# Constant rows spread by transfers, diagonal products over 128 rows, and another form of filler products

## The chip, the cores and the metric

The kernel runs on one core of one Trainium2 chip. The metric is device time in microseconds (us), the median of several runs; lower is better.

## The reference

A layer of a transformer over x of shape (16, 512, 128), in fp32: `x = x + LN(attention(LN(x)))`, then `x = x + LN(moe(LN(x)))`. What the change touches is the attention (16 heads of 8 elements, rope, a causal mask) and the order of the last batch's work:

```python
q = split_heads(x @ Wq + bq); k = split_heads(x @ Wk + bk); v = split_heads(x @ Wv + bv)
q = apply_rope(q, cos, sin); k = apply_rope(k, cos, sin)
att = jnp.einsum('bhqd,bhkd->bhqk', q, k) * (1.0 / math.sqrt(HS))
att = jnp.where(causal[None, None, :, :], att, jnp.float32(-10000000000.0))
att = jax.nn.softmax(att, axis=-1)
y = jnp.einsum('bhqk,bhkd->bhqd', att, v)
...
logits = xf @ gate_w + gate_b
scores = jax.nn.softmax(logits.astype(jnp.float32), axis=-1)
top_vals, top_idx = jax.lax.top_k(scores, TOPK)
```

The mixture has 16 experts, two for each token, and a shared expert for all.

## The kernel before, in words

**Tiling.** A batch is 512 tokens, four tiles of 128. For each batch: statistics and normalisation of x (VectorE `stats`, POOL `rstd` and `normal`), transposes `X`, projections `Q` and `V`, rope (`cos` on VectorE, `sin` and `R` on POOL), transposes `T`, and a split of q and k into three bf16 parts (ScalarE `T` and `second`, VectorE's subtraction in `T`, POOL `third`). SP writes the parts to DRAM (line 707) and reads them back as rows (`shuffle`, lines 625 to 639): 72 rows of `q4` and `k4` are all products of parts (3 x 3 x 8), 24 rows to a transfer, 8 source rows each read three times or from three parts. There are two such buffers, for even and odd batches, in one tile `qk4` of 128 partitions, with 16 heads of 512 bf16 elements for each side.

**Two passes.** Pass one (`p`, lines 1554 to 1568) computes the scores, and VectorE takes the maximum of each row (line 1324). The causal mask of a diagonal tile is made inside the product: rows 75 to 117 (`MROWS` = 118) hold a staircase, the same for each head, whose products push what lies ahead of the token down. Rows 72 to 74 hold ones on the side of k, and on that of q zeros in pass one and the negative maxima in pass two (`s`, lines 1514 to 1528, 75 rows). Then exp on ScalarE (line 978), masks on POOL, the products with v (`v`), the heads' transposes and normalisation, and the output projection (`Y`, `W`).

**The staircase.** POOL makes two tiles of 128 x 128 (`stair`, lines 803 to 815). Four copies (steps `stairs0` to `stairs3`) lay them over all heads of the two buffers, on partitions 64 to 127, 8192 elements each: `stairs0` and `stairs2` on VectorE (line 1232), `stairs1` and `stairs3` on ScalarE (line 1045). Rows 64 to 74 are overwritten later: SP waits for the copies (lines 682 and 683), fills the rows of ones with a transfer (line 685, once for each buffer) and then issues the shuffle. TensorE waits for `rows_filled` ahead of the first product of pass two (line 1518).

**Order.** Each engine runs through a list that is written out by hand: `START` (line 106) ahead of the first batch, `ORDER` for each batch, with steps of several batches interleaved, and `DRAIN` (line 113) behind the last one. A step's name is followed by the offset of its batch. In `START` VectorE has statistics of batch 0, `stairs0`, the bias and rope of batch 0, `stairs2`, statistics of batch 1, its part of the split of batch 0, in this order. POOL has `rstd` and `normal` of batch 1 ahead of `third` of batch 0. SP's queue is one list as well (`body`, lines 641 to 708): xt of batch 1, parts of batch 0, xt of batch 2, ones, first and second half of the shuffle of batch 0, parts of batch 1, and so on. Ahead of the loop stand the loads of the weights and the transfer of the blank rows (line 615).

**Fillers.** `kept_busy` (line 1441) issues products of 512 columns whose results nobody reads: 12 at the start, and in `DRAIN` 22 (`fill22`), 3 and 4, and others at the experts. `fill22` stands behind the up-projections `U2` of batch 14, while VectorE and POOL normalise the last batch; behind it come the transposes `rX` (line 1572), the gate `rL` (line 1579), the shared expert's products `D` (line 1511), `fill3` and the ranking `K` (line 1468).

Behind the batches lie the experts (144 blocks of 128 rows) and the sum for each token.

Of the kernel before, what the change touches and what calls it, by code (L numbers as in the profile page):

```python
# [6 lines left out]
F32 = mybir.dt.float32  # L7
# [7 lines left out]
P = 128  # L15
NT = 4
NH, HS = 16, 8
# [5 lines left out]
STAIR = 3  # L23
MROWS = SROWS + -(-P // STAIR)
HALF_ROWS = 64
AHEAD, APART = 2.0 ** 34, 2.0 ** 46
TOPK = 2
# [36 lines left out]
def wait(eng, sem, value):  # L64
# [41 lines left out]
START = (  # L106
# [76 lines left out]
def program(nc, x, Wq, bq, Wk, bk, Wv, bv, Wp, bp, gate_w, gate_b, w1, b1, w3, b3, w2, b2,  # L183
# [17 lines left out]
    with ctx:  # L201
# [30 lines left out]
        zero_row = sb("zero_row", [NPART, T], BF16)  # L232
        share = sb("share", [P, P], BF16)
        bp_rows = sb("bp_rows", [P, P], BF16)
        bp_part = sb("bp_part", [P, P], BF16)
# [58 lines left out]
        rows_filled = sem("rows_filled")  # L294
        k_stairs = sem("k_stairs")
        q_stairs = sem("q_stairs")
        x_in = sem("x_in")
# [50 lines left out]
        N_SHUFFLE = (2 * NPART + 1) * 16  # L348
        N_STAIR = 6
        N_W = 10 * 16  # L350
        x_v = x.rearrange("b (t p) c -> b p t c", p=P)
# [244 lines left out]
        def _(sp):  # L596
# [28 lines left out]
            def shuffle(b, e, half):  # L625
# [13 lines left out]
                sp.dma_start(q4[e][ROWS:SROWS, hs_, :], free_ap(zero_row[:], [[0, NH // 2], [1, T]])).then_inc(shuffled[e][half], 16)  # L639

            def body(i):
                e = i % 2
# [10 lines left out]
                if i > -4 and exists(i, 4):  # L653

                    wait(sp, xn_ready, i + 4)
                    apart(sp)
                    sp.dma_start(xt[:], x_v[i + 4]).then_inc(x_in, 16)
                if exists(i, 0):
                    maxima_in(i, e, 1)
# [17 lines left out]
                if exists(i, 2):  # L677

                    wait(sp, p2_scores, i * P2_N * NG + P2_N * NG // 2)
                    apart(sp)  # L680
                    if i < 0:
                        sp.wait_ge(k_stairs, i + 3)
                        sp.wait_ge(q_stairs, i + 3)
                        wait(sp, rows_filled, 16 * (i + 2))
                        sp.dma_start(k4[e][ROWS:SROWS, :, :], free_ap(onesb[0:NPART, :], [[0, NH * NT], [1, P]])).then_inc(rows_filled, 16)
                    sp.wait_ge(parts_out, 16 * (i + 3))
                    shuffle(i + 2, e, 0)
# [91 lines left out]
        def _(pool):  # L779
# [3 lines left out]
            nc.gpsimd.memset(share[:], 1.0 / 32).then_inc(ident0, 1)  # L783
            pool.wait_ge(ident0, 8)
            nc.gpsimd.iota(blank[:], pattern=[[TOPK * P, 2 * SPARE + ROW]], base=(TS - TOPK * (P + 1)) * P, channel_multiplier=TOPK,
# [174 lines left out]
        def _(act):  # L960

            act.wait_ge(ident_ready, N_IDENT + N_STAIR)
            def body(i):
                for step in steps_at(i, B):
# [57 lines left out]
                    elif step.what == "W":  # L1022
                        act.wait_ge(projected, b + 1)
                        wait(act, x1_out, 16 * b)
                        wait(act, r_centred, b)
                        nc.scalar.activation(z[:], unit[:, 0, :].rearrange("p (t c) -> p t c", t=NT),
                                             ACT.Copy).then_inc(z_biased, 1)
                    elif step.what == "V":
                        act.wait_ge(v_made, b + 1)
                        if b == 0:  # L1030
                            act.wait_ge(filled, 4)
                        wait(act, pv_done, (b - 1) * NG * NT)
                        nc.scalar.activation(free_ap(vext[e][:, 0, 0, :], [[NH * 32, NT], [32, NH], [1, HS]]),
                                             free_ap(unit[:, 0, :], [[P, NT], [HS, NH], [1, HS]]), ACT.Copy).then_inc(v_ready, 1)
                    elif step.what == "X":
                        act.wait_ge(x_transposed, b + 1)
                        wait(act, v_made, b - 2)
                        wait(act, qk_made, b - 2)
                        nc.scalar.activation(xnT[b % 3][:], unit[:, 0, :], ACT.Copy).then_inc(xnT_ready, 1)
                    elif step.what == "T":  # L1040
                        act.wait_ge(qk_transposed, b + 1)
                        wait(act, parts_out, 16 * b)
                        nc.scalar.activation(parts[:, :, 0, :], unit[:], ACT.Copy).then_inc(part1_ready, 1)
                    elif step.what == "stairs" and n % 2 == 1:
                        nc.scalar.activation(free_ap(qk4[HALF_ROWS:P, n - 1, 0, :], [[P, NH * NT], [1, P]]),
                                             free_ap(stairs[HALF_ROWS:P, 0, :], [[0, NH * NT], [1, P]]), ACT.Copy).then_inc(q_stairs, 1)
                    elif step.what == "second":
                        act.wait_ge(rest_ready, b + 1)
                        nc.scalar.activation(parts[:, :, 1, :], rest[:], ACT.Copy).then_inc(part2_ready, 1)
# [40 lines left out]
        def _(dve):  # L1090
# [128 lines left out]
            def body(i):  # L1219
                for step in steps_at(i, B):  # L1220
# [6 lines left out]
                    if step.what == "splits":  # L1227
                        splits()
                    elif step.what == "stairs" and n % 2 == 0:
                        if n == 0:  # L1230
                            dve.wait_ge(ident_ready, N_IDENT + N_STAIR)
                        nc.vector.tensor_copy(free_ap(qk4[HALF_ROWS:P, n + 1, 0, :], [[P, NH * NT], [1, P]]),
                                              free_ap(stairs[HALF_ROWS:P, 1, :], [[0, NH * NT], [1, P]])).then_inc(k_stairs, 1)
                    elif step.what == "fold":
# [202 lines left out]
        def _(pe):  # L1437
# [3 lines left out]
            def kept_busy(count):  # L1441

                for _ in range(count):
                    nc.tensor.matmul(heads_ps[:], onesb[:], free_ap(onesb[:], [[0, NT], [1, P]]), start=True, stop=True)

            kept_busy(FIRST_FILL)

            def body(i):
                for step in steps_at(i, B):
# [23 lines left out]
                    elif step.what == "fill":  # L1473
                        pe.wait_ge(heads_copied, B * NG)
                        kept_busy(n)
                    elif step.what == "counts":
# [37 lines left out]
                    elif step.what == "s":  # L1514
                        kb, hs_ = P2_UNITS[n]
                        u = g * P2_N + n
                        N = T - kb * P
                        if n == 0 and g == 0 and b < 2:
                            pe.wait_ge(rows_filled, 16 * (b + 1))
                        if n == 0 and g % (NG // 2) == 0:  # L1520
# [24 lines left out]
                    elif step.what == "M":  # L1545

                        misc_free(pe, b, step)
                        if b == 0 and n == 0:
# [4 lines left out]
                                            ident[:]).then_inc(max_transposed[n], 1)  # L1553
                    elif step.what == "p":
                        if n % (P1_N // 2) == 0:
                            pe.wait_ge(shuffled[e][n // (P1_N // 2)], through(b, e, N_SHUFFLE))
# [193 lines left out]
```

## Time and profile before

| | us |
|---|---|
| median of 3 runs (1123.71 to 1125.2) | 1124.75 |
| the profiled execution's own time | 1122.49 |
| its span | 1120.6 |
| TensorE's first product of pass one starts | 51.46 |
| fill22 starts; the next transposes start | 818.56; 826.73 |

[...] Times in rows are us from the span's start unless marked ns. PE is TensorE's products, PEld its weight loads, DVE VectorE, ACT ScalarE, POOL GpSimd, SP the engine that issues the transfers (SPq: its queue). L1566 is line 1566 of the kernel before. Products are pipelined, so that in a merged row the time from first start to last end counts, not the sum.

### The profile page before, as it was taken

The page shows a single profiled execution, that of the slowest core. Times are in us where ns is not written, and L with a number is a line of the kernel's source. Part 1 is how long each engine was busy: PE and PEld are TensorE (multiplying, and loading weights), DVE is VectorE, ACT ScalarE, POOL GpSimd, SP SyncE. Part 2 cuts the span into 40 slices and gives each one's busy share as a digit, 9 for nine tenths or more (in the row PEclk, how much of TensorE's full clock was granted, in tenths as well). Part 3 has the DMA queues.
Part 4 walks back from the last instruction along what each step waited for, and adds up shares of the span by engine and source line. Part 5 has one row for each costly group of instructions (what it writes and reads, how often), then busy time and mean ns, then how long its engine had stood idle before and what let it go on. Part 6 is the DMA issues. An engine that isn't in the chain of part 4 may idle for free.

```text
span 1120.6 us, 26491 instructions
## 1 busy us (share of the span) xinstructions
PE 1049.7 (94%) x8228; PEld 668.7 (60%) x8228; DVE 836.2 (75%) x2265; ACT 745.8 (67%) x1619; POOL 827.7 (74%) x976
## 2 busy tenths in 40 slices
PE   3479999999999999999999999999987999999996
PEld 2255565656656566566665656656454777878742
DVE  5478888888888888888888887787355777777644
ACT  5127778786787877878677787787732666666434
POOL 6546678788898888889788887666844767676757
PEclk8569999999999999999999999999988999999999
DMA  4333333414333232432424323241655444554386
GB/s 95 114 114 107 100 105 96 118 61 131 103 113 116 64 118 81 148 112 65 121 73 141 109 72 112 81 119 39 137 160 97 140 135 137 155 154 135 108 255 195
DMA packets 109747, 129.88 MB, mean 116 GB/s; under 512 B 17723, under 2 KB 90412, under 8 KB 105004
## 3 DMA queue, kind: packets, MB, share of 16 engines
q1 hardware_dynamic: 100908, 110.04, 34.7%
q0 software_dynamic: 8704, 18.17, 4.7%
q8 instruction: 69, 1.13, 0.4%
q14 instruction: 66, 0.54, 0.2%
HBM read 80.99 MB, written 45.50 MB: 113 GB/s over the span
## 4 chain that ended last, share of the span: by engine, by line
PE 76%; DVE 9%; issue 2%; DMA 2%; POOL 1%; ACT 1%; SPq 0%; POOLq 0%; DVEq 0%; ACTq 0%
PE heads_ps L1535 13%; PE score L1525 11%; PE wide L1677 8%; DVE mx L1324 7%; PE wide L1499 6%; PE wide L1564 6%; PE score L1511 4%; PE wide L1566 4%; PE wide L1660 3%; PE wide L1661 3%; PE score L1651 3%; PE wide L1598 2%; PE misc L1543 2%; PE wide L1590 1%; PE wide L1618 1%
## 5 line engine op out<-in xcount | busy, mean ns | idle before, releaser
L978 ACT ACTIVATE values<-score 128x512 f32<-128x512 f32 (+1 forms) x704 | 369.0, 558 | 90.4 <-PE score L1525 80.8
L1324 DVE TENSOR_REDUCE mx<-wide 128x2 f32<-128x1024 f32 (+3 forms) x384 | 387.8, 1040 | 47.3 <-PE wide L1566 44.4
L1525 PE MATMUL score<-qk 75*128 75x512 bf16 (+3 forms) x1024 | 230.0, 301 | 1.7 <-ACT values L978 0.9
L890 POOL TENSOR_SCALAR_AFFINE_SELECT values<-values 128x512 f32<-128x512 f32 x256 | 162.2, 644 | 88.0 <-ACT values L978 87.6
L935 POOL DMA_INDIRECT token_scratch<-spread,e_id x144 | 137.8, 957 | 71.2 <-issue 52.8
L1564 PE MATMUL wide<-qk 72*128 72x384 bf16 (+2 forms) x768 | 168.7, 280 | 8.4 <-DVE mx L1324 4.6
L1535 PE MATMUL heads_ps<-values 128*32 128x512 f32 (+3 forms) x2048 | 174.3, 441 | 0.2 <-POOL values L890 0.2
L1566 PE MATMUL wide<-qk 118*128 118x128 bf16 x1024 | 171.1, 223 | 2.5 <-DVE mx L1324 1.5
L879 POOL DMA_INDIRECT sorted_scratch<-zr,places x128 | 135.0, 1055 | 48.1 <-issue 26.2
L1525 PEld LDWEIGHTS score<-qk 75*128 75x128 bf16 x1024 | 84.8, 98 | 89.7 <-ACT values L978 46.8
L1564 PEld LDWEIGHTS wide<-qk 72*128 72x128 bf16 x768 | 76.0, 99 | 64.1 <-DVE mx L1324 18.8
L1566 PEld LDWEIGHTS wide<-qk 118*128 118x128 bf16 x1024 | 93.6, 99 | 31.3 <-issue 8.9
L1677 PE MATMUL wide<-qk,xnT 128*128 x288 | 108.8, 460 | 0.4 <-ACT xnT L1057 0.4
L1499 PE MATMUL wide<-hT,sw_sb 128*128 128x512 f32 (+1 forms) x192 | 92.3, 605 | 1.5 <-DVE s_h L1260 1.5
L1392 DVE SCALAR_TENSOR_TENSOR s_h<-s_th,wide 128x176 f32<-128x176 f32 x144 | 48.7, 338 | 47.9 <-ACT s_th L1074 47.3
L1535 PEld LDWEIGHTS heads_ps<-values 128*32 128x32 f32 x2048 | 48.6, 109 | 59.9 <-issue 43.5
L1074 ACT ACTIVATE s_th<-wide 128x176 f32<-128x176 f32 x144 | 45.7, 317 | 46.4 <-PE wide L1677 46.1
L900 POOL TENSOR_TENSOR front<-front,sin_sb 128x256 f32<-128x256 f32 x64 | 50.2, 789 | 17.1 <-DVE front L1301 17.1
L1651 PEld LDWEIGHTS score<-ident,s_th 128*88 128x88 f32 x288 | 35.3, 123 | 39.6 <-issue 24.6
L1660 PE MATMUL wide<-front,e_aT 88*128 x288 | 56.0, 275 | 0.0
L1661 PE MATMUL wide<-front,e_aT 89*128 x288 | 55.6, 274 | 0.0
L1063 ACT ACTIVATE e_aT<-score 88x256 f32<-88x256 f32 x144 | 54.7, 380 | 0.7 <-PE score L1651 0.7
(192 smaller groups left out, 1991.2 us busy)
## 6 DMA issues: line engine op xcount, KB each, us to landing
qk<-parts_scratch SPq DMA_DIRECT2D x192, 192.0 KB
parts_scratch<-spread SPq DMA_DIRECT2D x16, 768.0 KB, 8.4
qk<-sorted_scratch SPq DMA_DIRECT2D x144, 66.5 KB
front<-token_scratch SPq DMA_DIRECT2D x16, 512.0 KB, 4.8
xt<-attn_x SPq DMA_DIRECT2D x16, 256.0 KB, 8.5
xr<-attn_x SPq DMA_DIRECT2D x16, 256.0 KB, 8.8
x_scratch<-z SPq DMA_DIRECT2D x16, 256.0 KB, 6.0
shared_scratch<-s_out SPq DMA_DIRECT2D x16, 256.0 KB, 8.6
```

What stands on the lines that cost most here:

```text
L879: nc.gpsimd.indirect_dma_start(out=sorted_d[:, :], out_offset=bass.IndirectOffsetOnAxis(ap=places[e][:, n:n + 1], axis=0), in_=zr[e][:, n ...
L890: nc.gpsimd.affine_select(out=prob[n][:, :, 0:P], in_=prob[n][:, :, 0:P], compare_op=ALU.is_ge, fill=0.0, base=0, pattern=[[0, HG], [1, P] ...
L935: nc.gpsimd.indirect_dma_start(out=token_d[:, :], out_offset=bass.IndirectOffsetOnAxis(ap=e_id[j][:, k:k + 1], axis=0), in_=e_y[j][:, k, : ...
L978: nc.scalar.activation(free_ap(prob[kb][:, hs_[0], :], [[1, N * len(hs_)]]), score[SCORE_RING.buffer(b, step)][:, 0:N * len(hs_)], ACT.Exp ...
L1324: nc.vector.tensor_reduce(mx[:, h0:h0 + len(hs_), j:j + 1], src, axis=AX.X, op=ALU.max).then_inc(p1_max, 1)
L1499: nc.tensor.matmul(unit[0:m, part, :], w[:, at:at + m], hT[:], start=True, stop=True).then_inc(done, 1)
L1525: last = nc.tensor.matmul(score[SCORE_RING.buffer(b, step)][:, k * N:(k + 1) * N], k4[e][0:SROWS, h, kb * P:(kb + 1) * P], q4[e][0:SROWS, ...
L1535: last = nc.tensor.matmul(heads_ps[32 * h4:32 * h4 + 32, n * P:T], vext[e][:, n, g * HG + h4, :], prob[n][:, h4, :], start=(n == 0), stop= ...
L1564: nc.tensor.matmul(o[:, 0:j * P], q4[e][0:ROWS, h, j * P:L], k4[e][0:ROWS, h, 0:j * P], start=True, stop=True)
L1566: last = nc.tensor.matmul(o[:, j * P:L], q4[e][0:MROWS, h, j * P:L], k4[e][0:MROWS, h, j * P:L], start=True, stop=True)
L1660: nc.tensor.matmul(o, e_aT[k % 2][0:HALF, 0, :], w2_sb[0:HALF, expert, 0, :], start=True, stop=False)
L1677: nc.tensor.matmul(wide[k % 2][:, 0, 0:2 * INTER], e_xT[k % 2][:], w13_sb[:, of[BG + k], :], start=True, stop=True).then_inc(e_up, 1)
```

## The change

The four copies over all heads go. ScalarE now lays the staircase over the first two heads of buffer 0 only, for each side (1024 elements on partitions 64 to 127). SP then spreads rows 75 to 127 with transfers from SBUF to SBUF: ahead of its loop over the other 14 heads of buffer 0, one transfer a side, with the rows of ones of buffer 0 as a third; and behind the issue of xt of batch 1, when those three have landed, the same for the 16 heads of buffer 1. TensorE's wait for these rows moves from the first product of pass two to the first of pass one. The diagonal products of pass one go over 128 rows instead of 118. The 22 fillers become 25 others: four in bf16 and twelve in rounded fp32 (512, 256 and 128 columns) over halves of the rows, which take turns, then nine in rounded fp32 over all rows. POOL fills their operand once, at the start.

```diff
@@ -21,8 +21,10 @@
 STAIR = 3
-MROWS = SROWS + -(-P // STAIR)
+MROWS = P
 HALF_ROWS = 64
+LONG_FILL = 22
+LAID = 2
 AHEAD, APART = 2.0 ** 34, 2.0 ** 46
@@ -104,7 +106,7 @@
 START = (
-    "stairs1@1 rstd@1 X@1 stats@1 stairs0@1 Q@1 normal@1 cos@1 stairs2@1 sin0@1 stats@2 V stairs3@1 sin1@1 T@1 sin2@1 splits@1 second@1 sin3@1 X@2 fold@1 "
+    "rstd@1 X@1 stats@1 Q@1 normal@1 cos@1 sin0@1 stats@2 V sin1@1 T@1 sin2@1 splits@1 second@1 sin3@1 X@2 fold@1 "
     "R@1 rstd@2 normal@2 Q@2 cos@2 X third0@1 third1@1 stats@3 sin0@2 rstd@3 p0 p1 p2 normal@3 sin1@2 p3 T@2 "
@@ -231,6 +233,7 @@
         share = sb("share", [P, P], BF16)
+        rounded = sb("rounded", [P, T], mybir.dt.float32r)
         bp_rows = sb("bp_rows", [P, P], BF16)
@@ -292,8 +295,7 @@
         rows_filled = sem("rows_filled")
-        k_stairs = sem("k_stairs")
-        q_stairs = sem("q_stairs")
+        stairs_set = sem("stairs_set")
         x_in = sem("x_in")
@@ -347,6 +349,7 @@
         N_STAIR = 6
+        N_ROWS = 3 * 16
         N_W = 10 * 16
@@ -638,6 +641,17 @@
+            def constant_rows(e):
+
+                h = 0 if e else LAID
+                for side in range(2):
+                    sp.dma_start(qk4[SROWS:P, 2 * e + side, h:NH, :].rearrange("p h t -> p (h t)"),
+                                 free_ap(qk4[SROWS:P, side, 0, :], [[0, (NH - h) // LAID], [1, LAID * T]])).then_inc(rows_filled, 16)
+                sp.dma_start(k4[e][ROWS:SROWS, :, :], free_ap(onesb[0:NPART, :], [[0, NH * NT], [1, P]])).then_inc(rows_filled, 16)
+
+            sp.wait_ge(stairs_set, 2)
+            constant_rows(0)
+
             def body(i):
@@ -655,6 +669,9 @@
                     sp.dma_start(xt[:], x_v[i + 4]).then_inc(x_in, 16)
+                if i == -3:
+                    sp.wait_ge(rows_filled, N_ROWS)
+                    constant_rows(1)
                 if exists(i, 0):
@@ -678,11 +695,6 @@
                     apart(sp)
-                    if i < 0:
-                        sp.wait_ge(k_stairs, i + 3)
-                        sp.wait_ge(q_stairs, i + 3)
-                        wait(sp, rows_filled, 16 * (i + 2))
-                        sp.dma_start(k4[e][ROWS:SROWS, :, :], free_ap(onesb[0:NPART, :], [[0, NH * NT], [1, P]])).then_inc(rows_filled, 16)
                     sp.wait_ge(parts_out, 16 * (i + 3))
@@ -781,7 +793,8 @@
             nc.gpsimd.memset(share[:], 1.0 / 32).then_inc(ident0, 1)
-            pool.wait_ge(ident0, 8)
+            nc.gpsimd.memset(rounded[:].bitcast(F32), 1.0).then_inc(ident0, 1)
+            pool.wait_ge(ident0, 9)
             nc.gpsimd.iota(blank[:], pattern=[[TOPK * P, 2 * SPARE + ROW]], base=(TS - TOPK * (P + 1)) * P, channel_multiplier=TOPK,
@@ -960,6 +973,10 @@
             act.wait_ge(ident_ready, N_IDENT + N_STAIR)
+            for side in range(2):
+                nc.scalar.activation(free_ap(qk4[HALF_ROWS:P, side, 0, :], [[P, LAID * NT], [1, P]]),
+                                     free_ap(stairs[HALF_ROWS:P, side, :], [[0, LAID * NT], [1, P]]), ACT.Copy).then_inc(stairs_set, 1)
+
             def body(i):
@@ -1041,9 +1058,6 @@
                         nc.scalar.activation(parts[:, :, 0, :], unit[:], ACT.Copy).then_inc(part1_ready, 1)
-                    elif step.what == "stairs" and n % 2 == 1:
-                        nc.scalar.activation(free_ap(qk4[HALF_ROWS:P, n - 1, 0, :], [[P, NH * NT], [1, P]]),
-                                             free_ap(stairs[HALF_ROWS:P, 0, :], [[0, NH * NT], [1, P]]), ACT.Copy).then_inc(q_stairs, 1)
                     elif step.what == "second":
@@ -1226,11 +1240,6 @@
                         splits()
-                    elif step.what == "stairs" and n % 2 == 0:
-                        if n == 0:
-                            dve.wait_ge(ident_ready, N_IDENT + N_STAIR)
-                        nc.vector.tensor_copy(free_ap(qk4[HALF_ROWS:P, n + 1, 0, :], [[P, NH * NT], [1, P]]),
-                                              free_ap(stairs[HALF_ROWS:P, 1, :], [[0, NH * NT], [1, P]])).then_inc(k_stairs, 1)
                     elif step.what == "fold":
@@ -1443,6 +1452,21 @@
+            def kept_busy_in_halves():
+
+                halves = [slice(k * HALF_ROWS, (k + 1) * HALF_ROWS) for k in range(2)]
+                banks = heads_ps, score[0]
+                for k in range(4):
+                    nc.tensor.matmul(banks[k % 2][:], onesb[halves[k % 2], :], free_ap(onesb[halves[k % 2], :], [[0, NT], [1, P]]),
+                                     start=True, stop=True)
+                for width in (T, 2 * P, P):
+                    for k in range(4):
+                        nc.tensor.matmul(banks[k % 2][:, 0:width], rounded[halves[k % 2], 0:P], rounded[halves[k % 2], 0:width],
+                                         start=True, stop=True)
+                for width in (T, 2 * P, P):
+                    for k in range(3):
+                        nc.tensor.matmul(heads_ps[:, 0:width], rounded[:, 0:P], rounded[:, 0:width], start=True, stop=True)
+
             kept_busy(FIRST_FILL)
@@ -1472,7 +1496,11 @@
                         pe.wait_ge(heads_copied, B * NG)
-                        kept_busy(n)
+                        if n == LONG_FILL:
+                            pe.wait_ge(exp_done, B * NG * P2_N)
+                            kept_busy_in_halves()
+                        else:
+                            kept_busy(n)
                     elif step.what == "counts":
@@ -1515,8 +1543,6 @@
                         N = T - kb * P
-                        if n == 0 and g == 0 and b < 2:
-                            pe.wait_ge(rows_filled, 16 * (b + 1))
                         if n == 0 and g % (NG // 2) == 0:
@@ -1552,6 +1578,8 @@
                     elif step.what == "p":
+                        if n == 0 and b < 2:
+                            pe.wait_ge(rows_filled, N_ROWS * (b + 1))
                         if n % (P1_N // 2) == 0:
...
                         j, hs_ = P1_UNITS[n % len(P1_UNITS)]
```

## Rows read from the trace of the kernel before

**Rows 1.** The page: busy time of TensorE (with weight loads and VectorE), and 40 slices.

```profile
PE 1049.7 (94%) x8228; PEld 668.7 (60%) x8228; DVE 836.2 (75%) x2265; ACT 745.8 (67%) x1619; POOL 827.7 (74%) x976
...
PE   3479999999999999999999999999987999999996
```

**Rows 2.** Windows of the front: length, busy time of each engine, PEclk, DMA share, GB/s.

```profile
0.00:51.50 51.50, 18.99 (x59) 11.82 (x60) 23.69 (x53) 19.69 (x9) 33.18 (x52) 0.69 0.42 102
```

**Rows 3.** Timeline of the front, engines: start, length, engine, line, operation, idle before.

```profile
5.34 7.03 ACT L1045 ACTIVATE qk<-stairs 64x8192 bf16<-64x8192 bf16 x1 [3.27 <-POOL stairs L807]
...
7.18 5.28 PE L1444 MATMUL heads_ps<-onesb 128*128 128x512 bf16 x12 [7.18 <-DVE values L1101]
...
8.49 2.29 DVE L1232 COPY qk<-stairs 64x8192 bf16<-64x8192 bf16 x1
8.66 2.22 POOL L820 TENSOR_SCALAR vareps<-mv 128x4 f32<-128x4 f32 x1 [3.35 <-issue]
...
20.62 5.79 POOL L900 TENSOR_TENSOR front<-front,sin_sb 128x256 f32<-128x256 f32 x4 [6.38 <-DVE front L1301]
...
21.76 2.70 DVE L1232 COPY qk<-stairs 64x8192 bf16<-64x8192 bf16 x1
...
29.03 0.23 POOL L820 TENSOR_SCALAR vareps<-mv 128x4 f32<-128x4 f32 x1
```

**Rows 4.** Timeline of the front: SP's issues, statistics of batch 1, first product.

```profile
12.13 0.43 SPq L615 DMA_DIRECT2D sorted_scratch<-blank  x1
...
24.50 0.88 DVE L1122 BATCH_NORM_STATS2 st<-xt 128x6 f32<-128x128 f32 x4
...
36.93 0.37 SPq L707 DMA_DIRECT2D parts_scratch<-spread  x1
...
40.76 0.69 SPq L632 DMA_DIRECT2D qk<-parts_scratch  x1
...
51.46 0.48 PE L1564 MATMUL wide<-qk 72*128 72x384 bf16 x1 [3.08 <-DMA qk<-zero_row]
```

**Rows 5.** Windows, for the last two columns: DMA share of 16 engines and GB/s.

```profile
19.00:20.00 1.00, 1.00 (x9) 0.99 (x7) 0.75 (x1) 0.00 (x0) 0.00 (x0) 0.78 1.06 152
20.00:21.00 1.00, 0.27 (x3) 0.07 (x1) 0.96 (x2) 0.67 (x2) 0.38 (x1) 1.00 0.10 24
...
42.00:50.00 8.00, 1.09 (x4) 0.72 (x4) 0.98 (x7) 0.60 (x1) 6.11 (x9) 0.50 0.49 153
...
836.50:837.00 0.50, 0.50 (x2) 0.26 (x2) 0.37 (x2) 0.00 (x0) 0.00 (x0) 1.00 0.72 283
1068.00:1069.00 1.00, 0.88 (x4) 0.30 (x2) 0.00 (x0) 0.00 (x0) 0.00 (x0) 1.00 1.00 410
```

**Rows 6.** Groups by form, whole span: the diagonal products and their weight loads.

```profile
L1566 PE MATMUL wide<-qk 118*128 118x128 bf16 x1024 | 171.1, 223 | 2.5 <-DVE mx L1324 1.5 <-DVE front L1301 0.9
...
L1566 PEld LDWEIGHTS wide<-qk 118*128 118x128 bf16 x1024 | 93.6, 99 | 31.3 <-issue 8.9 <-DVE mx L1324 5.5 <-DVE front L1301 1.0
```

**Rows 7.** Timeline of the last batches, TensorE: products and one weight load.

```profile
806.15 2.90 PE L1511 MATMUL score<-sw_sb,s_aT 128*128 128x128 f32 x24
...
815.13 3.60 PE L1499 MATMUL wide<-hT,sw_sb 128*128 128x512 f32 x8
...
818.56 4.91 PE L1444 MATMUL heads_ps<-onesb 128*128 128x512 bf16 x22
...
826.73 0.63 PE L1572 MATMUL wide<-ident,zr 128*128 128x128 f32 x4 [3.25 <-DVE zr L1191]
...
829.60 5.47 PE L1511 MATMUL score<-sw_sb,s_aT 128*128 128x128 f32 x24
...
835.48 0.10 PEld L1468 LDWEIGHTS misc<-regionb,onesb 128*128 128x128 bf16 x1
835.69 0.22 PE L1468 MATMUL misc<-regionb,onesb 128*128 128x128 bf16 x1
```

**Rows 8.** Windows behind fill22; the third column from the right is the granted clock.

```profile
829.00:835.00 6.00, 6.00 (x29) 5.94 (x30) 3.34 (x23) 0.26 (x1) 2.00 (x3) 0.50 0.11 36
```

## The prediction

> **What bounds the kernel now.** I read the page's busy shares and slices first [rows 1]: TensorE is busy for 94% of the span and for nine tenths or more of nearly every slice, except the first three (28 us each). So the middle is bound by TensorE, and a change there pays only if it shortens products. The front is another matter: in the first 51.5 us TensorE works for 19 us [rows 2]. There a chain runs from the first batch's input over statistics, rope and the three-way split to its transfers, and TensorE's first product of pass one starts at 51.46, released by a transfer [rows 4]. All later work is in a fixed order behind that product, so whatever moves it moves the end by as much. The third place is the last batch, where the filler stands [rows 7].
>
> **Copies taken away.** ScalarE loses two copies of 8192 elements (7.03 us) and gets two of 1024, by their size an eighth, say 1 us each [rows 3]. They end near 8 us, also with the added POOL memset ahead of the stairs (POOL idles for 3.35 us behind them [rows 3]). SP reaches the new wait only behind its issue at 12.13 [rows 4], so that wait costs nothing. VectorE loses two copies of 2.29 and 2.70 us. While these ran, POOL was slow: one tiny operation took 2.22 us instead of the 0.23 that it takes at 29.03, four sine products 5.79 [rows 3]. Taken alone this would help: the first by 2.0 us, of which some 1.8 count, as TensorE's first filler runs until 12.46 [rows 3]; the second by up to the copy's 2.70. That is some 4.5 us on the chain, if nothing later holds it.
>
> **Transfers put in.** SP now issues three transfers in front of the loop (thus ahead of xt of batch 1), and three more ahead of the parts of batch 0 (36.93 before), behind a wait until the first three have landed. Issuing them costs some 0.7 us each (the first shuffle took 0.69 [rows 4]). The two issues of the rows of ones, at 38 and 65, go; SP waited there for the parts anyway. What matters is the data. A large transfer has 53 rows (partitions 75 to 127): 14 heads of 1 KB are 14.3 KB a row, 0.76 MB for each of two sides, 1.52 MB for buffer 0; 16 heads make 1.74 MB for buffer 1.
>
> At what rate? No transfer of before has 53 rows, so I bound it. The fastest would be all 16 engines: 410 GB/s at share 1.00 [rows 5], 25.6 GB/s each. But the shuffles (24 rows written, 8 rows read three times each) run from 42 to 50 us at a share of 0.49 and 153 GB/s [rows 5], though several of them are queued at once: they occupy eight engines, the same eight, and not the sixteen, or twelve, into which 24 rows could be cut. Eight divides both 24 and 8. The reading that fits: a transfer is cut evenly, by a number that divides the slowest dimension of both sides, always over the same engines. 53 is prime; both sides have it; no number up to 16 divides it, so one engine carries each large transfer, and both use the same one. [...]
>
> What does one engine move in 2 KB pieces? The nearest row is the store of the shared expert's output, also in pieces of 2 KB: 283 GB/s at share 0.72 [rows 5] is 24.6 GB/s an engine. I take that; the ends are 25.6 and the shuffles' 153/(0.49 x 16) = 19.5. Then:
> - The engine is free of the blank rows' transfer at 20.0 (share 1.06, then 0.10 [rows 5]). 1.52 MB at 24.6 take 61.8 us: 81.8, landed at about 83.
> - xt of batch 1 stands behind that on the same engine; VectorE's statistics of batch 1 are queued ahead of its part of the split, POOL's normalisation of batch 1 ahead of the third part. From these statistics to the issue of the parts before took 24.50 to 36.93, 12.4 us [rows 4], so the parts are issued by 96.
> - SP is released at 83 and issues the second three. 1.74 MB from 84: 70.6 us, until 154.6. The parts of batch 0 are behind them on that engine: 48 KB, 2 us, landed near 158 (late by all this; SP's shuffles wait for them).
> - From the first shuffle's issue to the first product were 10.7 us (40.76 to 51.46 [rows 4]): 168.7 instead of 51.5. **Shift: 117 us**, and the 4.5 us from the copies are gone, since the chain now waits for transfers.
>
> At 25.6 GB/s the two take 127 us instead of 132 and the shift is 112; at 19.5 they take 167 and it is 152.
>
> The wait on TensorE moves from the first product of pass two to the first of pass one. Behind it stand all products of the front and the splits of batch 1; VectorE's maxima wait for it. For batch 0 it asks for the first three alone, landed at 83, and the shuffles end later still, so it adds nothing of its own.
>
> **Diagonal products over 128 rows.** 118 rows: 223 ns a product and 99 ns a weight load, 1024 times [rows 6]. A bf16 product of 128 rows and 128 columns in the last batch takes 0.22 us and its load 0.10 [rows 7]. Zero for either sign; the added rows multiply zeros of the k side.
>
> **Filler.** The 22 products of 512 columns take 4.91 us from 818.56; then TensorE idles 3.25 us until 826.73 [rows 7]. The clock falls behind that: half speed from 829 to 835 [rows 8], and 24 products that take 2.90 us elsewhere take 5.47 [rows 7]. The new 25 products have 2048 columns in bf16 and 6272 in rounded fp32. At the bf16 rate (0.21 us for 512) they end at 822, 1.4 us earlier than now; at that of one of the fp32 products (3.60 us for eight of 512, 0.43 each [rows 7]) at 824.7; at twice that, as plain fp32 takes two for one product, at 829.9, which holds the next transposes up by 3.2 us. If the halves run side by side it is less. If the clock stays up, the last batch wins at most the 2.6 us between 5.47 and 2.90. So -2.6 to +3.2; I take 0, in the middle: the gap gets smaller, but some 2 us of it stay.
>
> **Sum.** On the profiled execution, 1122.49 us (span 1120.6 and 1.9 around it): +117 + 0 + 0 = 1239.5. The median of the runs, 1124.75, is 2.3 above that execution: **1242 us**.
>
> **Rivals.**
> 1. Two engines: each side's transfer goes to another engine. Against it: the queued shuffles never pass half of the engines [rows 5]. The two sides then overlap, 66 us less: shift 51, 1176 us. Chance 0.07.
> 2. The other side, faster: the transfers are spread over all 16 engines. For it: wide transfers get there [rows 5]; against it, the 0.49. 1.52 MB then take 3.9 us, xt of batch 1 lands near 24.7, just when its statistics start now (24.50), the second three are through by 32, and the 4.5 us of the copies count: 1120 us, with the filler 1117.6 to 1123.4. It decides from about 300 GB/s upwards. Chance 0.12.
> 3. No difference: spread, but only over half of the engines, 205 GB/s at 25.6 each (153 at the shuffles' rate). The first three land at 27.4, the parts are out near 35, but the second three hold their engines until 38: the parts land near 41, as now. 1125 us, at 153 GB/s 6 more. [...] Chance 0.05.
>
> **How the numbers follow.** The forecast has 0.76; its own range is 1231 (25.6 GB/s, the filler's gain) to 1283 (19.5, its loss), with 3 us either way for the landing times that I estimated. With the two engines (at 25.6 GB/s and with the gain 1170) 0.83 is held by 1170 to 1283; the other two cases are left out. A measurement of this kernel tells about 0.2% (2.2 us) from no change: slower 0.83, same 0.05 (the third rival), faster 0.12 (the second).
>
> **What would show it.** Right: between 20 and 155 us a DMA share near 0.06 at about 25 GB/s; TensorE's first pass-one product near 169, released by a transfer; statistics of batch 1 waiting for xt until about 83; everything from there on as before, only later; POOL's first tiny operation at 0.23 us. Wrong: a share near 1 behind 20 us and the first product before 51; or a share of 0.12 (two engines). The filler is right if products L1511 of the last batch take between 2.9 and 5.5 us and the transposes start by 827. The prediction is wrong altogether if 53 rows are not carried by one engine.

## The result and the profile after

The changed kernel takes 1236.27 us (median of 8 runs, 1235.26 to 1240.81) where the kernel before takes 1123.92 (8 runs beside it): a ratio of 1.1009, 95% interval 1.0991 to 1.1026. It is slower by 112 us. The profiled execution took 1234.79 us, its span is 1232.8, 112.2 longer than that of before.

I read the page first, TensorE's share and its 40 slices of 31 us each, against [rows 1]:

```profile
PE 1043.6 (85%) x8231; PEld 667.4 (54%) x8231; DVE 829.5 (67%) x2263; ACT 733.8 (60%) x1619; POOL 824.3 (67%) x977
...
PE   3010059999999999999999999999997799999996
```

TensorE is busy about as long as before (1043.6 us against 1049.7). What is new is nearly empty: slices two to five, from 31 to 154 us. The next views look there. Windows of that stretch (length, busy time of each engine, granted clock of TensorE as a share of full speed, DMA share of 16 engines, GB/s), against [rows 5]:

```profile
25.00:70.00 45.00, 0.59 (x3) 0.19 (x1) 0.00 (x0) 1.02 (x1) 0.00 (x0) 0.50 0.07 26
85.00:140.00 55.00, 4.88 (x14) 3.69 (x14) 4.46 (x11) 0.60 (x1) 4.77 (x4) 0.53 0.07 26
...
145.00:150.00 5.00, 0.00 (x0) 0.00 (x0) 0.00 (x0) 0.00 (x0) 0.00 (x0) 0.50 0.49 174
```

One engine of sixteen is a share of 0.0625. For 45 and again for 55 us the transfers ran at 0.07 and 26 GB/s, and once they were through (the last row; its first 2 us are still their end, then come the parts of batch 0), the same 16 engines moved 174 GB/s at 0.49 in the mean and 338 at 0.94 from 147 to 149 us. SP's issues in the timeline (start, length; x2 are two issues in one row) show what stood in the queue:

```profile
12.60 25.84 SPq L648 DMA_DIRECT2D qk<-qk  x2
38.48 31.47 SPq L650 DMA_DIRECT2D qk<-onesb  x1
70.09 4.96 SPq L671 DMA_DIRECT2D xt<-attn_x  x1
79.73 27.82 SPq L648 DMA_DIRECT2D qk<-qk  x2
107.59 31.87 SPq L650 DMA_DIRECT2D qk<-onesb  x1
139.58 7.12 SPq L719 DMA_DIRECT2D parts_scratch<-spread  x1
...
152.76 0.72 SPq L635 DMA_DIRECT2D qk<-parts_scratch  x1
```

And the two waits of the chain, VectorE's statistics of batch 1 and TensorE's first product of pass one (the last column is the idle time ahead and what ended it), against [rows 4]:

```profile
80.53 0.87 DVE L1136 BATCH_NORM_STATS2 st<-xt 128x6 f32<-128x128 f32 x4 [62.31 <-DMA xt<-attn_x]
...
85.74 2.27 POOL L933 TENSOR_TENSOR spread<-spread 128x512 bf16<-128x512 f32 x2
...
164.25 0.48 PE L1592 MATMUL wide<-qk 72*128 72x384 bf16 x1 [3.88 <-DMA qk<-zero_row]
```

The statistics wait 62.31 us for xt, which stands behind the first three transfers. The split of batch 0 is ready at 88.0 (85.74 + 2.27), but the parts are issued at 139.58 and reach the shuffle at 152.76. The first product comes at 164.25 instead of 51.46: 112.8 us. From there to the end of the span are 1068.6 us, before 1069.1. So everything else in this change comes to -0.6 us.

The front ahead of that gained what it could not use. The timeline, against [rows 3]:

```profile
5.81 2.00 ACT L977 ACTIVATE qk<-stairs 64x1024 bf16<-64x1024 bf16 x2 [3.73 <-POOL stairs L820]
...
8.65 0.23 POOL L833 TENSOR_SCALAR vareps<-mv 128x4 f32<-128x4 f32 x1 [2.88 <-issue]
...
13.73 1.97 PE L1626 MATMUL wide<-wqkv,xnT 128*128 128x256 f32 x8 [0.78 <-ACT xnT L1056]
...
17.11 3.73 POOL L913 TENSOR_TENSOR front<-front,sin_sb 128x256 f32<-128x256 f32 x4 [4.87 <-DVE front L1310]
...
23.65 1.94 PE L1633 MATMUL wide<-ident,front 128*128 128x128 f32 x8 [7.06 <-POOL front L924]
```

In the kernel before, two of these were:

```profile
15.73 3.48 PE L1598 MATMUL wide<-wqkv,xnT 128*128 128x256 f32 x8 [0.78 <-ACT xnT L1039]
...
29.21 1.94 PE L1605 MATMUL wide<-ident,front 128*128 128x128 f32 x8 [8.95 <-POOL front L911]
```

Two short copies on ScalarE take 2.00 us together; POOL's first tiny operation is 0.23 us instead of 2.22, the sine products 3.73 instead of 5.79, and the products of q and k 1.97 instead of 3.48, as TensorE now reaches them with the clock still up (granted 1.00 from 13 to 16 us; in the kernel before it was 0.50 from 16 to 18). The turned tiles of batch 0 come at 23.65; before it was 29.21. That is 5.6 us: 2.0 from the first copy, 1.5 from the clock, 2.1 from the second copy. Then all engines wait.

At the other end, the filler of the last batch, against [rows 7]:

```profile
931.58 0.38 PE L1460 MATMUL heads_ps<-onesb 64*128 64x512 bf16 x1
931.58 0.38 PE L1460 MATMUL score<-onesb 64*128 64x512 bf16 x1
...
932.76 1.59 PE L1468 MATMUL heads_ps<-rounded 128*128 128x512 f32 x9
939.42 1.09 PE L1600 MATMUL wide<-ident,zr 128*128 128x128 f32 x4 [5.07 <-DVE zr L1205]
...
942.98 5.02 PE L1539 MATMUL score<-sw_sb,s_aT 128*128 128x128 f32 x24
```

The two lines at 931.58 are products over one half of the rows each: they start at the same time and take 0.38 us each. All sixteen half products together, 5632 columns, take 1.41 us (931.35 to 932.76); one after the other at the 0.22 us for 512 columns of the old filler they would take 2.4, an estimate. The filler is 3.0 us long (its first product starts at 931.35, the last ends at 934.35) instead of 4.91, and the idle time behind it has grown from 3.25 to 5.07 us. The transposes behind it start 11.60 us after the products of line 1527, as before (826.73 - 815.13; 939.42 - 927.82). The 24 products of line 1539 take 5.02 us, most of it still at the low clock (granted 0.56 in these 5.02 us).

### The profile page after: what moved, and what is told of

Read it like the earlier page. It is cut to its first block, busy times and chain, and to the rows that moved or that the text cites. A ratio compares the mean times of both kernels' runs of the same rounds, so it can differ in the third digit from the quotient of the medians.

```text
span 1232.8 us, 26498 instructions
## 1 busy us (share of the span) xinstructions
PE 1043.6 (85%) x8231; PEld 667.4 (54%) x8231; DVE 829.5 (67%) x2263; ACT 733.8 (60%) x1619; POOL 824.3 (67%) x977
## 4 chain that ended last, share of the span: by engine, by line
PE 70%; DVE 8%; POOL 2%; issue 1%; ACT 1%; DMA 0%; SPq 0%; POOLq 0%; DVEq 0%; ACTq 0%
PE heads_ps L1561 12%; PE score L1551 10%; PE wide L1705 7%; DVE mx L1333 7%; PE wide L1527 6%; PE wide L1592 5%; PE wide L1594 4%; PE score L1539 3%; PE wide L1688 3%; PE wide L1689 3%; PE score L1679 3%; PE wide L1626 2%; PE misc L1569 2%; PE wide L1618 1%; PE wide L1646 1%
## 5 line engine op out<-in xcount | busy, mean ns | idle before, releaser
L1594 PE MATMUL wide<-qk 128*128 128x128 bf16 x1024 | 171.2, 223 | 2.6 <-DVE mx L1333 1.5
L1613 PE MATMUL wide<-ident,xn 128*128 128x128 f32 x64 | 11.1, 303 | 128.7 <-POOL xn L842 128.7
L1594 PEld LDWEIGHTS wide<-qk 128*128 128x128 bf16 x1024 | 93.5, 99 | 31.7 <-issue 8.9
L1136 DVE BATCH_NORM_STATS2 st<-xt 128x6 f32<-128x128 f32 x64 | 13.8, 279 | 122.2 <-DMA xt<-attn_x 122.2
L833 POOL TENSOR_SCALAR vareps<-mv 128x4 f32<-128x4 f32 x32 | 7.7, 240 | 125.0 <-DVE mv L1140 121.5
L1613 PEld LDWEIGHTS wide<-ident,xn 128*128 128x128 f32 x64 | 8.6, 155 | 130.8 <-issue 129.2
```

Source lines behind the costliest of these rows:

```text
L1594: last = nc.tensor.matmul(o[:, j * P:L], q4[e][0:MROWS, h, j * P:L], k4[e][0:MROWS, h, j * P:L], start=True, stop=True)
```

## Experiments

My theory was: one engine carries each 53-row transfer, since the number of rows decides how many engines share it, and both groups of transfers stand in the chain ahead of batch 0's first product. The rivals: a rate that belongs to these partitions, whatever the number of rows; the size of a transfer; only one of the two groups in the chain.

**48, 47 and 46 rows.** In the changed kernel the rows that are carried (and multiplied) end at 122, 121 or 120 instead of 127; the staircase itself needs those up to 117. `MROWS` takes the place of `P` in both sides of the transfers:

```diff
-MROWS = P
+MROWS = SROWS + 48
...
-sp.dma_start(qk4[SROWS:P, 2 * e + side, h:NH, :].rearrange("p h t -> p (h t)"),
+sp.dma_start(qk4[SROWS:MROWS, 2 * e + side, h:NH, :].rearrange("p h t -> p (h t)"),
```

> The large transfers carry 48 rows (75 to 122) instead of 53, the products 123. Theory (a transfer is cut evenly by a number that divides its rows; 16 divides 48): all engines carry it, the first three are through some 4 us after 20.0, xt of batch 1 is not late, the 4.5 us of the copies count; first product near 47, 1120 us (1117 to 1124). Rival A (the rate of some 26 GB/s belongs to copies within these partitions, whatever the rows): 48/53 of the 126 us of transfers are left, 1224. Rival B (half of the engines at most): the parts land as in the kernel before, 1125.

> 47 rows, a prime again. Theory: one engine for both sides, the two groups take 47/53 of 59 and 67.5 us, 14.4 us less: 1222. DMA share 0.07 at 26 GB/s. Rival A (a rate for these partitions): 1222 too. Rival C (it is the size: transfers of more than about 0.7 MB a side are slow, smaller ones fast): 1120, as with 48 rows.

> 46 rows, 2 x 23. Theory: two engines carry each, share 0.12 to 0.13 at 52 GB/s; 1.32 MB take 25.6 us from 20.0, 1.51 MB 29.3 more, the parts of batch 0 land near 77, the first product comes near 93: 1166. Rival A (a rate for these partitions): 46/53 of 126 us, 1219.

Measured: 48 rows 1129.46 us (ratio to the kernel before 1.0047, 1.0030 to 1.0063), 47 rows 1222.29, 46 rows 1165.91. One row fewer than 48 costs 93 us, and one fewer still gives 56 of them back; no rate of the partitions and no size does that. The windows of 47, of 46 and of 48 rows, in this order:

```profile
25.00:70.00 45.00, 0.58 (x3) 0.18 (x1) 0.00 (x0) 1.02 (x1) 0.00 (x0) 0.50 0.07 26
```

```profile
25.00:40.00 15.00, 0.59 (x3) 0.19 (x1) 0.00 (x0) 1.02 (x1) 0.00 (x0) 0.50 0.14 52
```

```profile
24.00:28.00 4.00, 1.58 (x8) 1.18 (x6) 0.00 (x0) 1.02 (x1) 0.00 (x0) 0.50 1.09 142
...
35.00:36.00 1.00, 0.00 (x0) 0.00 (x0) 0.00 (x0) 0.00 (x0) 0.92 (x2) 0.50 0.93 180
```

The DMA share is 0.07, 0.14 and 1.09: one engine, two, all. The first products came at 150.15, 94.11 and 58.41. The reading of the prediction, an even cut by a number that divides the rows, agrees with each of these runs: up to 16 nothing but 1 divides 47 and 53 (share 0.07 for both), 2 divides 46 (0.14), 16 divides 48 (1.09).

With 48 rows I was wrong by 9.5 us all the same. All engines are busy, but together they move 142 GB/s in the first group and 172 to 182 in the second (32 to 37 us), not the 410 of [rows 5]: a third to under a half of it each. So 1.38 MB take some 10 us, xt of batch 1 is late (its statistics start at 31.15, before at 24.50), the second group follows, and the first product comes 7 us later than in the kernel before. (The profiled execution is the longest of the eleven, 1135.72 us; the 7 us put on the time of before give 1129.5, which is near the median.)

**The second group later.** 53 rows; the second three transfers go from ahead of the parts of batch 0 to behind its shuffles:

```diff
-                if i == -3:
-                    sp.wait_ge(rows_filled, N_ROWS)
-                    constant_rows(1)
...
                     shuffle(i + 2, e, 1)
+                if i == -2:
+                    sp.wait_ge(rows_filled, N_ROWS)
+                    constant_rows(1)
```

> 53 rows, but the second three transfers are issued behind the shuffles of batch 0, not ahead of its parts. Theory (both groups stand in the chain, one after the other, on one engine): the parts of batch 0 are out near 93, the first product comes near 108 instead of 164, 56 us earlier. The second group then runs from about 106 to 174 and holds up batch 1, whose first product stood 52 us behind that of batch 0: wanted near 160, its shuffle through near 187, some 26 us back: 1206 (1195 to 1215). Rival (batch 1 has the room): 1180. Rival (the first group alone sets the shift, the second is hidden anyway): 1236, no change.

Measured: 1236.74 us, no gain at all, though the first product came at 102.87, 61 us earlier. My theory of the chain was too short. What became of the 61 us, in the timeline:

```profile
102.61 32.96 SPq L648 DMA_DIRECT2D qk<-qk  x2
135.61 33.79 SPq L650 DMA_DIRECT2D qk<-onesb  x1
169.51 4.98 SPq L719 DMA_DIRECT2D parts_scratch<-spread  x1
174.61 2.35 SPq L671 DMA_DIRECT2D xt<-attn_x  x1
...
181.65 0.87 DVE L1136 BATCH_NORM_STATS2 st<-xt 128x6 f32<-128x128 f32 x4 [59.82 <-DMA xt<-attn_x]
...
183.68 0.50 PE L1592 MATMUL wide<-qk 72*128 72x384 bf16 x1 [60.76 <-DVE mx L1333]
```

SP is held at its issues from 102.61 to 174.49, so the next xt is not issued before 174.61. VectorE's statistics of that batch wait for it for 59.82 us, the maxima of batch 0 are queued behind them, and TensorE waits 60.76 us for a maximum in the middle of batch 0. I had thought of batch 1's shuffle only. The last rival's 1236 is met in the number alone: the second group was not hidden, it took the 61 us back at another wait. In both places tried the group costs about the same: all engines work in a fixed order across batches, and SP's queue feeds all of them.

**Both groups out of the way.** 48 rows, xt of batch 1 ahead of the first group, the second group behind the shuffles. The second run has a longer filler in addition (`range(14)` for `range(3)` in its last loop), the third keeps the second group ahead of the parts:

```diff
-            sp.wait_ge(stairs_set, 2)
-            constant_rows(0)
...
                     sp.dma_start(xt[:], x_v[i + 4]).then_inc(x_in, 16)
                 if i == -3:
-                    sp.wait_ge(rows_filled, N_ROWS)
-                    constant_rows(1)
+                    sp.wait_ge(stairs_set, 2)
+                    constant_rows(0)
```

> 48 rows, and neither group stands in the chain: xt of batch 1 is issued ahead of the first group, the second group behind the shuffles of batch 0. Theory: at the some 145 GB/s that both groups reached with 48 rows the first 1.38 MB take 9.5 us and are through by 27, before the parts of batch 0; the statistics of batch 1 don't wait; what the copies gave back on ScalarE, VectorE and POOL (the turned tiles of batch 0 at 23.65 instead of 29.21) then counts: first product at 47, 1119.5 us. Rival (the front gains nothing from the copies): 51.5 and 1124. Rival (the second group now holds up batch 1): over 1126.

> The same with the last, full-width part of the filler repeated 14 times instead of 3, 11 x 896 columns or 4.1 us more, so that TensorE idles for about 1 us instead of 5 ahead of the last batch's transposes. Theory (the gap costs the clock): the 24 products of the last batch that take 5.0 to 5.5 us take 2.9, and the time is 2 to 2.6 us below the run with the short filler. Rival (nothing behind them waits for these products): the same time.

> 48 rows, xt of batch 1 ahead of the first group, but the second group ahead of the parts of batch 0 as in the change. Theory (each group costs the chain its own time): the statistics start at 22.6, the parts are issued near 31 but stand behind the second group, which runs from 29 to near 41; they land near 42 and the first product comes near 54 instead of 46: 1127. Rival (only the first group was in the way): 1120.

The first took 1119.64 us, ratio to the kernel before 0.9948 (0.9935 to 0.9961): 5.8 us faster by the ratio, 4.6 by the medians (1124.28 beside it). Its front, in the timeline:

```profile
22.55 0.87 DVE L1136 BATCH_NORM_STATS2 st<-xt 128x6 f32<-128x128 f32 x4 [4.33 <-DMA xt<-attn_x]
...
31.37 0.39 SPq L719 DMA_DIRECT2D parts_scratch<-spread  x1
...
35.22 0.72 SPq L635 DMA_DIRECT2D qk<-parts_scratch  x1
...
45.28 1.29 SPq L648 DMA_DIRECT2D qk<-qk  x2
...
45.97 0.48 PE L1592 MATMUL wide<-qk 72*128 72x384 bf16 x1 [3.07 <-DMA qk<-zero_row]
```

The first product comes at 45.97, 5.5 us earlier than before: the copies' gain, now that no transfer eats it. The profiled execution is the longest of its five (1123.18 us; the others 1118.52 to 1119.78) and lost this gain again further on: the shared expert's 24 products ahead of the filler start at 805.90, before at 806.15, and from 750 to 800 us its granted clock is 0.93, before 1.00. In the control that is read below, with the first product at 46.01, they start at 801.08, so the gain of the front can last. With the second group ahead of the parts it is 1132.62 us (1.0066, 1.0051 to 1.0082; I had expected 1127) and the first product comes at 59.43, which I had expected at 54: SP is held at the issues (3.99 us at the second group's last, 3.39 at the parts), and the parts, issued at 37.56, share the engines with that group (share 0.85 and 155 GB/s from 37.5 to 42), so that the shuffle starts at 48.51 and not at 42 to 43. With 48 rows too the second group is thus what must not stand there; xt ahead of the first group, alone, bought nothing (1129.46 without it).

The longer filler: 1118.05 us, ratio 0.9935 (0.9922 to 0.9947), 1.6 us below the run without it. The intervals overlap, so the size is not settled, but the trace shows the effect. First without, then with the longer filler:

```profile
821.45 1.60 PE L1468 MATMUL heads_ps<-rounded 128*128 128x512 f32 x9
827.53 1.09 PE L1600 MATMUL wide<-ident,zr 128*128 128x128 f32 x4 [4.48 <-DVE zr L1205]
...
831.10 4.40 PE L1539 MATMUL score<-sw_sb,s_aT 128*128 128x128 f32 x24
```

```profile
817.28 6.66 PE L1468 MATMUL heads_ps<-rounded 128*128 128x512 f32 x42
823.95 0.63 PE L1600 MATMUL wide<-ident,zr 128*128 128x128 f32 x4
...
826.24 2.92 PE L1539 MATMUL score<-sw_sb,s_aT 128*128 128x128 f32 x24
```

With no gap ahead of the transposes these take 0.63 instead of 1.09 us and the 24 products 2.92 instead of 4.40; the granted clock over these products is 1.00 instead of 0.65. From the 24 products of this kind ahead of the filler to those after the next (805.90 to 846.75 without, 803.36 to 841.38 with) the traces differ by 2.8 us.

**Filler alone, diagonal alone.** Each is put into the kernel before, with nothing else of the change:

```diff
-                        kept_busy(n)
+                        if n == LONG_FILL:
+                            pe.wait_ge(exp_done, B * NG * P2_N)
+                            kept_busy_in_halves()
+                        else:
+                            kept_busy(n)
```

```diff
-MROWS = SROWS + -(-P // STAIR)
+MROWS = P
```

> The kernel before with the change's filler alone (halves of the array, rounded operands, the memset of the rounded tile). Theory: the filler is 3.0 us long instead of 4.91 and leaves a gap of 5 us instead of 3.2; the clock falls as before, a little earlier: no difference, 0 within 1 us. Rival (the earlier fall costs): 1 to 2 us slower.

> The kernel before with the diagonal products over 128 rows instead of 118, nothing else. Theory: 223 ns a product and 99 ns a load as before: no difference, 0 within 1 us. Rival (rows cost time): 10/118 of 223 ns for 1024 products, up to 19 us slower.

The filler alone: 1124.36 us, ratio 1.0000 (0.9988 to 1.0012). The diagonal alone: 1124.32 us, 0.9994 (0.9983 to 1.0006). Neither makes a difference that a measurement can tell. The diagonal products over 128 rows, grouped over the whole span of the changed kernel, are those of [rows 6] to the nanosecond:

```profile
L1594 PE MATMUL wide<-qk 128*128 128x128 bf16 x1024 | 171.2, 223 | 2.6 <-DVE mx L1333 1.5
...
L1594 PEld LDWEIGHTS wide<-qk 128*128 128x128 bf16 x1024 | 93.5, 99 | 31.7 <-issue 8.9
```

**Where the transfers lie.** Three kernels made from the one with both groups out of the way; the source is now a tile of zeros, `low`, read from partitions 0 to 47, or from 75 to 122, or (for two more transfers ahead of the group, which itself reads from 75 to 122) from 32 to 95. They leave the staircase out, rows 75 to 122 hold zeros; their single executions (1116.70, 1118.96 and 1124.14 us) are no measure of the change, and only the rates are read:

```diff
-free_ap(qk4[SROWS:MROWS, side, 0, :], [[0, (NH - h) // LAID], [1, LAID * T]])
+free_ap(low[0:MROWS - SROWS, :], [[0, (NH - h) // LAID], [1, LAID * T]])
...
+                    for side in range(2):
+                        sp.dma_start(qk4[32:96, 2 + side, :, :].rearrange("p h t -> p (h t)"),
+                                     free_ap(low[32:96, :], [[0, NH // LAID], [1, LAID * T]])).then_inc(wide_set, 16)
```

> As the run with 48 rows that keeps both groups out of the chain, but the transfers read from partitions 0 to 47 of a tile of zeros (the staircase rows are left out, so only the rate is read) and write to partitions 75 to 122. Theory (the 145 GB/s are the limit of the way into and out of partitions 75 to 122, shared by reading and writing): with the reading elsewhere up to twice the rate, some 290 GB/s between 22 and 28, and the first group through some 4 us earlier. Rival (it is the form of the copy, 2 KB pieces from one place of the on-chip memory to another): 145 GB/s as before, share 1.1.

> The control: the same tile of zeros, read from its partitions 75 to 122, the ones that are written. Theory: 145 GB/s, share 1.1. Rival (the rate comes from the one tile that was read and written at once): 290 GB/s here too.

> As the control with the tile of zeros, with two more transfers ahead of the first group, of 64 rows each, read from partitions 32 to 95 and written to partitions 32 to 95, half below 64 and half above, 2 x 1.05 MB; behind them the first group as before, in partitions 75 to 122. Only the rate is read. Theory (the limit belongs to the way into the partitions from 64 up): the added pair passes 145 GB/s clearly, towards 290, and is through by 24 to 25 with the pieces of the same size. Rival (the limit belongs to copies from one place of the on-chip memory to another, wherever they lie): 145 to 160 GB/s for the added pair too, through near 31.

The windows of the three, in this order (the last has the added 64-row pair from 22 to 26 and the 48-row group from 28 on):

```profile
24.00:26.00 2.00, 1.60 (x8) 1.19 (x6) 0.22 (x4) 0.37 (x1) 1.36 (x3) 0.50 1.06 145
```

```profile
24.00:26.00 2.00, 1.59 (x8) 1.19 (x6) 0.15 (x3) 0.37 (x1) 1.43 (x3) 0.50 1.06 143
```

```profile
22.00:24.00 2.00, 0.36 (x2) 0.39 (x3) 1.18 (x8) 0.00 (x0) 1.90 (x4) 0.50 1.05 408
...
28.00:30.00 2.00, 1.33 (x5) 0.91 (x5) 1.01 (x3) 1.48 (x2) 0.93 (x1) 0.50 0.83 156
```

Reading from other partitions changes nothing (145 GB/s against 143), against my theory of a way shared by reading and writing. But 64 rows in partitions 32 to 95 pass 408 GB/s in the same form, against the rival, and the 48-row group behind them in the same kernel is back at 156. So it is not the form of the copy; it goes with where (or in how many rows) it writes. What sets the 142 to 182 GB/s in partitions 75 to 122 stays open, and so does why the second group of the 48-row run is faster (172 to 182) than the first (142): 48 rows from partition 75 on and 64 rows from 32 on differ in rows per engine too (3 and 4, divided over 16), and no run separates the two.

## Why the prediction was right, and where it was off

- **One engine** was right, and was the whole result: 53 and 47 rows run at a share of 0.07, 46 at 0.14, 48 at 1.09. Of the kernel before only the shuffles' 0.49 spoke for a cut by the number of rows [rows 5]; the runs with 46, 47 and 48 rows show it. The second rival of the prediction (all engines, 1120 us) named the right condition but the wrong price: with all engines the same places of issue give 1129.46 us, as the engines pass 142 to 182 GB/s and not 410. The third rival's sum at 153 GB/s, 6 us more than 1125, was the nearest to that.
- **The rate** was the mis-sized term: I took 24.6 GB/s an engine, and the windows show 26 in round numbers, so my upper end of 25.6; there the prediction had a shift of 112 us, and 112.8 came. These 4.2 us are most of the 5.7 between 1242 and 1236.27; the rest of the kernel gave 0.6, and the median stood 1.5 us above the profiled execution and not 2.3.
- **Issuing at 0.7 us each** failed. SP was held for 25.84 and 31.47 us at the first three issues and for 27.82 and 31.87 at the second: by these rows it runs about one transfer ahead of the engine. The parts were thus issued at 139.58 and not by 96. I take it that this cost nothing here, as they would have stood behind the same transfers, but no run shows it; in the run with the second group later it decided the time.
- **The order of the chain** (xt of batch 1, statistics, second group, parts, shuffle) was right: statistics at 80.53 (forecast 83), shuffle at 152.76 (158), first product at 164.25 (168.7).
- **The copies** were right in kind and worth more: 5.6 us at the turned tiles, 5.5 at the first product of the run where they count, instead of 4.5. The first copy gave 2.0 us (forecast 1.8) and the second 2.1 (up to 2.7); left out was that TensorE's products of q and k keep their clock when they come earlier (1.97 us for 3.48, the 1.5 us that the sum lacked).
- **The diagonal** at zero was right (0.9994, 0.9983 to 1.0006), and the moved wait never showed: the first product was released by the shuffle's transfer.
- **The filler** at zero was right in the sum (alone 1.0000, 0.9988 to 1.0012), but the step to it failed, and the zero came by luck. I took the middle of three prices and let the gap shrink. The rounded products took 0.27 us for 512 columns where the bf16 ones took 0.22 (the longer filler and the old one), and the halves ran side by side (the lines at 931.58); the filler is shorter than at my lowest price and the gap grew by 1.8 us. The time stayed: the granted clock was low behind either gap (0.50 from 829 to 835 [rows 8]; 0.56 over the 5.02 us), and the transposes wait for VectorE, not for the filler. The bound of 2.6 us for a clock that stays up has the right size: the longer filler got 1.6 by the medians.

## What to carry to other kernels

Before a transfer is put in place of a copy, count its slowest dimension: 47 or 53 rows, both prime, left it to one engine (DMA share 0.07), and a row more or less can be worth 90 us (46, 47, 48 rows: 1166, 1222, 1129 us). Then ask what stands behind it in its queue, across batches and not only on the chain that was drawn: moving the second group only moved the wait. With 48 rows, xt issued first and the second group behind the shuffles the idea pays, 1119.64 us against 1124.28, and 1118.05 with the gap of the filler closed.

## What the runs showed of the hardware that was not expected

- SP's issues lasted about as long as a large transfer. With 53 rows a row of one or two issues took 25.5 to 33.8 us (25.84 and 31.47 at the first three of the changed kernel, 32.96 and 33.79 with the second group later); from 38.5 to 69.9 us, under the 31.47, the DMA share was 0.07 at 26 GB/s. The transfers are 0.76 and 0.87 MB each, by an estimate 29 and 33 us at that rate. With 48 rows, at 142 to 182 GB/s, an issue took 0.6 to 4.1 us.
- The DMA share did not tell the rate: at a share of 0.83 to 1.1 the same form of copy moved 142 to 182 GB/s into partitions 75 to 122, and 408 GB/s at 1.05 into 32 to 95. Read from partitions 0 to 47 or from 75 to 122, it moved 145 and 143.
- The 42 products in rounded fp32 of the longer filler, 14 x 896 = 12544 columns, took 6.66 us, 0.27 us for 512 columns. The 22 in bf16 of the kernel before took 0.22 each [rows 7]. Plain fp32 took 0.45 us a row of the trace (3.60 us for eight) [rows 7], and each of the four products behind those eight makes two rows, so 0.90 us a product. And two products over one half of the rows each, into `heads_ps` and `score`, started at the same time and took 0.38 us each (the two lines at 931.58).
